# A decoder kernel: in its second attention, units' copies ahead of the squares, the entries' keys joined to the heads' keys, and the output projection moved next to the values

## The chip, the cores and the metric

The kernel runs on one core of a Trainium2 chip. One launch computes the whole two-layer decoder. The metric is the device time of the launch in microseconds (us).

The engines have short names here: PE multiplies matrices (PEld is its weight load), DVE is the vector engine, ACT the scalar engine with its activation functions, POOL is GpSimd, and SP issues the transfers. Each has its own instruction queue and works in that order; semaphores join the queues.

## The reference

Six parts follow one another: attention, cross attention and a mixture of experts for each of two layers. The change lies in the fourth, the second layer's attention, and in one transfer of the third. The fourth, cut to what matters (4 turns of 256 rows, 16 heads of 128 columns, after the kernel's shapes; `entries` are 64 rows for each turn, each a weighted sum of 4 rows):

```python
q = rope(rmsnorm((x @ Wq + bq) by heads, qn_w), pos)
w_cmp = softmax((x @ Wcmp + bcmp) by groups of 4)
entries = sum over 4 of w_cmp * x                      # 64 rows
ck = rope(rmsnorm(entries @ Wk + bk, kn_w), block_ends)
cv = entries @ Wv + bv
sc = where(causal, q @ ck.T * scale, NEG)              # 64 columns for each row
tv, ti = top_k(sc, 8)
ctx_sparse = softmax over the eight, times cv[ti]
lk, lv = rope(rmsnorm(x @ Wlk + blk, kn_w), pos), x @ Wlv + blv
sl = where(band of 128, q @ lk.T * scale, NEG)
ctx_local = softmax(sl) @ lv
out = ((ctx_sparse + ctx_local) * 0.5) @ Wo + bo
x = layernorm(x + out)
```

## The kernel before

Each of the six parts is one function, and a barrier of all engines stands between two parts. `ffn` is the third and the sixth part, `attn1` the fourth.

`attn1` works through 4 turns of 256 rows, here called batches (`b`), in slots. A batch has 24 slots (`NTASK`): slots 0 and 1 of each three compute the scores of a head, the third has none. `head_of(n)` says which head. In every slot PE also projects one unit: four heads' queries or keys, or values, of 128 rows (`unit_of`: two of q, two of k, two of v, so six units, or six slots, serve four heads). I call three slots a triple and six a pair: triple A projects q, q, k, triple B projects k, v, v.

A unit of q or k then goes through a chain: DVE adds the bias (`bias_in`, L1907), ACT squares it (`squares`, L1792), DVE sums the squares (`norm_in`, L1914 to L1916), POOL takes the root (`unit_at`, L2074), DVE scales (`unit_normed`, L1923), POOL rotates (`rotated_at`, L1618 to L1622), PE transposes it through a bank of PSUM (`turn`, L1671), and ACT copies it out (`turned`, L1808) to `qT` or `kT`. A head goes from PE (`scores`, L1720 to L1724) to DVE (`maxima`, L1966 to L1978), ACT (`heads`, L1837 to L1842), DVE (`normalise`, L1985 to L1989) and back to PE, which turns its probabilities ("l", copied by L1813). A pair of heads also has a sparse part, which goes through POOL and DVE and is turned as "x" (copied by L1817). `values` (L1738 to L1740) multiplies by v, ACT copies the context (L1878), and `project_out` (L1752) adds to the output.

All that is turned shares two banks in a fixed order, which `ring(slot)` writes out: in a slot the units first, then "l", then "x". Turn number n waits until turn n-2 has been copied out. So where a slot turns a unit, an "l" and an "x", the "x" waits for the copy of the unit.

The order of work on an engine is the order of the loop over slots in its block. What belongs to an earlier slot is found by its lag: `pair_behind(slot, 7)` is the pair of heads whose `project_out` comes seven slots after. In each batch's slots 11 to 18 the entries of the next batch are made between the rest (`entry_weights`, `entry_sums`, `entries`), and their keys are copied to `ckT`.

At the start of `attn1`, SP loads the biases, tables and gains (`load_attn1_rows`, 10 transfers into the region `side`), then the weights of the next part. In `ffn` that region holds the gate and up weights.

## Time and profile before

| | |
|---|---|
| device time, median of 3 runs | 1891.97 us (1886.1 to 1893.27) |
| profiled execution, its own time | 1889.87 us |
| its span in the trace | 1888.3 us |
| PE busy over the span | 1609.7 us (85%) |
| DVE busy | 1118.4 us (59%) |
| POOL busy | 771.8 us (41%) |
| ACT busy | 721.7 us (38%) |

The profiled execution's own time is 1.57 us over its span: that lies around the first and the last instruction. Shares are means over six parts with different limits, so a change in one part is read from that part's stretch: `attn1` lies from about 960 us to 1565 us.

### The profile page before, as it was taken

What the parts mean: (1) busy time and instruction counts of PE and PEld (TensorE: products, weight loads), DVE (VectorE), ACT (ScalarE), POOL (GpSimd) and SP (SyncE); (2) the same over time, 40 slices, a digit from 0 to 9 for tenths busy, and PEclk for the clock granted to TensorE, in tenths of its full rate; (3) what the DMA queues carried; (4) which work ended last, traced back from release to release, by engine and by line L of the source; (5) the groups of instructions that cost most, each with busy time, mean ns of one, the idle gap of its engine ahead of it and who ended that gap; (6) DMA issues with size and microseconds to landing.
All of it is one profiled execution on the core that took longest, in us unless ns stands there. A gap on an engine that the chain in (4) does not pass through costs nothing. (4 is left out here: it accounts for less than half of the span.)

```text
span 1888.3 us, 24205 instructions
## 1 busy us (share of the span) xinstructions
PE 1609.7 (85%) x7591; PEld 1179.5 (62%) x7626; DVE 1118.4 (59%) x2878; ACT 721.7 (38%) x1736; POOL 771.8 (41%) x901
## 2 busy tenths in 40 slices
PE   8899588988898986899967888788888887869997
PEld 7788377767777775465634566566566566734745
DVE  4887478888887874433235666656666745533231
ACT  4556265656565662211013344344334333311010
POOL 4984346565555543001024454554554532200101
PEclk9999799999999997999978999989999998779999
DMA  9334552232222302500030000000000004000000
GB/s 311 147 157 179 238 231 90 90 112 112 90 90 112 112 23 79 213 1 0 0 135 1 1 1 1 1 1 1 1 1 1 1 1 147 1 1 0 1 0 23
DMA packets 37134, 127.71 MB, mean 68 GB/s; under 512 B 6064, under 2 KB 22704, under 8 KB 24336
## 3 DMA queue, kind: packets, MB, share of 16 engines
q1 hardware_dynamic: 37008, 126.17, 17.8%
q8 instruction: 62, 1.02, 0.2%
q14 instruction: 64, 0.52, 0.1%
HBM read 104.14 MB, written 22.02 MB: 67 GB/s over the span
## 5 line engine op out<-in xcount | busy, mean ns | idle before, releaser
L126 POOL TENSOR_TENSOR x_and_work<-x_and_work 128x512 f32<-128x512 f32 x20 | 22.4, 1122 | 484.2 <-DVE x_and_work L118 483.6
L1646 PE MATMUL ps<-big,x_and_work 128*128 128x512 f32 x384 | 205.4, 662 | 4.4 <-DVE x_and_work L1933 4.4
L1671 PE MATMUL ps<-consts,x_and_work 128*128 128x128 f32 x532 | 87.3, 286 | 96.9 <-DVE x_and_work L1989 43.5
L1444 POOL TENSOR_TENSOR x_and_work<-x_and_work,consts 128x4 f32<-128x4 f32 x88 | 89.5, 1022 | 178.2 <-DVE x_and_work L1325 177.6
L1671 PEld LDWEIGHTS ps<-consts,x_and_work 128*128 128x128 f32 x532 | 62.5, 145 | 139.0 <-DVE x_and_work L1989 60.8
L684 PE MATMUL ps<-x_and_work,side 128*128 128x512 f32 (+1 forms) x272 | 135.2, 621 | 7.6 <-DVE x_and_work L887 7.6
L783 ACT ACTIVATE x_and_work<-ps 128x512 f32<-128x512 f32 (+1 forms) x68 | 40.5, 597 | 256.2 <-PE ps L684 256.2
L885 DVE TENSOR_TENSOR x_and_work<-ps,x_and_work 128x512 f32<-128x512 f32 (+1 forms) x66 | 45.6, 691 | 148.3 <-PE ps L702 76.0
L690 PE MATMUL ps<-x_and_work,side 128*128 128x512 f32 (+1 forms) x272 | 129.0, 597 | 0.0
L710 PE MATMUL ps<-big,x_and_work 128*128 128x256 f32 (+1 forms) x544 | 125.5, 388 | 0.0
L1121 PE MATMUL ps<-ring,xq 128*128 128x512 f32 x384 | 119.2, 442 | 7.2 <-issue 5.9
L710 PEld LDWEIGHTS ps<-big,x_and_work 128*128 128x128 f32 (+1 forms) x544 | 101.9, 192 | 22.0 <-issue 9.1
L1646 PEld LDWEIGHTS ps<-big,x_and_work 128*128 128x128 f32 x384 | 74.0, 214 | 59.7 <-issue 54.3
L2074 POOL TENSOR_TENSOR big<-big,consts 128x4 f32<-128x4 f32 x64 | 64.9, 1014 | 100.6 <-DVE big L1916 79.0
L1208 PE MATMUL ps<-wproj,cq 128*128 128x256 f32 x512 | 80.4, 301 | 25.4 <-POOL cq L1468 25.2
L1618 POOL TENSOR_TENSOR x_and_work<-x_and_work,side 128x256 f32<-128x256 f32 (+1 forms) x68 | 42.0, 618 | 134.8 <-DVE x_and_work L1923 134.8
L1363 DVE TENSOR_TENSOR x_and_work<-x_and_work 128x512 f32<-128x512 f32 (+1 forms) x96 | 90.5, 943 | 7.5 <-issue 0.4
L690 PEld LDWEIGHTS ps<-x_and_work,side 128*128 128x128 f32 (+1 forms) x272 | 51.7, 190 | 68.2 <-issue 68.2
L684 PEld LDWEIGHTS ps<-x_and_work,side 128*128 128x128 f32 (+1 forms) x272 | 51.8, 195 | 65.8 <-issue 54.6
L1208 PEld LDWEIGHTS ps<-wproj,cq 128*128 128x128 f32 x512 | 67.2, 195 | 36.8 <-POOL cq L1468 35.8
L1236 ACT ACTIVATE x_and_work<-ps 128x512 f32<-128x512 f32 x88 | 52.6, 597 | 94.1 <-PE ps L1121 66.5
L1121 PEld LDWEIGHTS ps<-ring,xq 128*128 128x128 f32 x384 | 74.4, 198 | 21.5 <-issue 6.1
(325 smaller groups left out, 4178.7 us busy)
## 6 DMA issues: line engine op xcount, KB each, us to landing
ring<-blocks SPq DMA_DIRECT2D x48, 1024.0 KB, 5.0
blocks<-ring SPq DMA_DIRECT2D x20, 1024.0 KB, 3.9
wproj<-blocks SPq DMA_DIRECT2D x8, 1024.0 KB, 12.4
side<-in_f_wg SPq DMA_DIRECT2D x2, 2112.0 KB, 9.4
side<-in_f_wu SPq DMA_DIRECT2D x2, 2112.0 KB, 11.1
big<-in_b_wproj SPq DMA_DIRECT2D x1, 4096.0 KB, 29.0
big<-in_f_wd SPq DMA_DIRECT2D x2, 2048.0 KB, 16.5
big<-in_b_wq SPq DMA_DIRECT2D x1, 2048.0 KB, 13.1
```

What stands on the lines that cost most here:

```text
L684: last = nc.tensor.matmul(ps[0:m, c % 2, :], wg[:, k, c * P:c * P + m], xT[:, k, :], start=k == 0, stop=k == HC - 1)
L690: last = nc.tensor.matmul(ps[0:m, 2 + c % 2, :], wu[:, k, c * P:c * P + m], xT[:, k, :], start=k == 0, stop=k == HC - 1)
L710: last = nc.tensor.matmul(ps[:, 6 + t // 2, (t % 2) * H:(t % 2 + 1) * H], hT[0:m, c, t * P:(t + 1) * P], wd[0:m, c, :], start=c == 0, stop ...
L885: after(nc.vector.tensor_tensor(gu[0:m, c % 2, :], ps[0:m, 2 + c % 2, :], sg[0:m, c % 2, :], ALU.mult))
L1121: last = nc.tensor.matmul(bank, xq[:, j, k * S + t * P:k * S + (t + 1) * P], block[:, place % RING, part, k, :], start=k == part == 0, sto ...
L1208: last = nc.tensor.matmul(ps[:, 6, t * H:(t + 1) * H], cq[:, pair % 2, i, t * P:(t + 1) * P], wproj[:, c // 4, part, c % 4, :], start=Fals ...
L1236: nc.scalar.activation(sq[:, i % 2, :], ps[:, BANK[n % 3], :], ACT.Square).then_inc(sq_ready, 1)
L1363: nc.vector.tensor_tensor(rows, rows, sums.unsqueeze(2).to_broadcast(rows.shape), ALU.mult).then_inc(pn_ready, 1)
L1444: nc.gpsimd.tensor_tensor(rr[:, i % 2, :], ss[:, i % 2, :], g.minus_half[0:P, 0:HG], ALU.pow).then_inc(rr_ready, 1)
L1646: last = nc.tensor.matmul(ps[:, PJ_BANK[u % 2], :], xT[:, b % 2, c, t * P:(t + 1) * P], wt[:, c, cols], start=c == 0, stop=c == HC - 1)
L1671: last = nc.tensor.transpose(ps[:, BANK[n % 2], a * P:(a + 1) * P], tile, ident)
L2074: nc.gpsimd.tensor_tensor(rr[:, i % 2, :], ss[:, i % 2, :], g.minus_half[:, 0:HG], ALU.pow).then_inc(rr_ready, 1)
```

## The change

Five edits, four of them in `attn1`:

- The entries' keys have no tile of their own any more. `kT` is 64 columns wider for each head, and the entries' keys stand in front of the head's keys. ACT writes them to the four heads of buffer 0 in one copy, and copies them to buffer 1 with one more instruction per batch (`entries_again`, in slot 1, after the "l" copy). PE waits for this (`ck_ready`) at head 4. The scores of a head are then three matmuls in place of five: the mask, the first 128 queries with 192 columns, the other 128 with 320. The columns in the PSUM bank are in another order, so the mask and what DVE and ACT read move too.
- In slots without scores, ACT copies a turned unit (and the batch's turned rows, and the entries' keys) ahead of `squares`; before, it copied all that is turned after `squares`.
- `project_out` has lag 6 in place of 7: it moves from the slot without scores to the second slot with scores, ahead of that slot's "l" turn. `add_x` and `norm` come one slot earlier with it, and there is one slot less.
- `load_attn1_rows` moves from the start of `attn1` to the end of `ffn`'s queue of SP in the first layer, behind a wait for the last product of gate and up (`h_ready`).
- The mask constants are laid out anew, in the same number of columns.

```diff
 def ffn(nc, g, pre, layer, load, load_behind=None):
...
                 load(sp)
+                sp.wait_ge(h_ready, HB * FC)
+                load_behind(sp)
...
-    qT, kT, v = w.f32(2, HG, S), w.f32(2, HG, S), w.f32(2, NT, HG * P)
+    qT, kT, v = w.f32(2, HG, S), w.f32(2, HG, NC + S), w.f32(2, NT, HG * P)
...
-    NSLOT = B * NTASK + 8
+    NSLOT = B * NTASK + 7
...
             def scores(b, n):
...
                 if h == 0:
                     pe.wait_ge(ring_out, place[b, "c", 0] + 1)
+                if h == 4:
+                    pe.wait_ge(ck_ready, b + 1)
...
                 nc.tensor.matmul(bank, identb, g.mask_sparse, start=True, stop=False)
-                nc.tensor.matmul(bank[:, 0:P], q[:, 0:P], kk[:, 0:P], start=False, stop=False)
-                nc.tensor.matmul(bank[:, 384:448], q[:, 0:P], cc, start=False, stop=False)
-                nc.tensor.matmul(bank[:, P:384], q[:, P:S], kk, start=False, stop=False)
-                nc.tensor.matmul(bank[:, 448:512], q[:, P:S], cc, start=False, stop=True).then_inc(sc_ps, 1)
+                nc.tensor.matmul(bank[:, 0:NC + P], q[:, 0:P], kk[:, 0:NC + P], start=False, stop=False)
+                nc.tensor.matmul(bank[:, NC + P:512], q[:, P:S], kk, start=False, stop=True).then_inc(sc_ps, 1)
...
-                bm, m = pair_behind(slot, 7)
+                bm, m = pair_behind(slot, 6)
                 if bm is not None:
                     project_out(bm, m)
...
                 elif kind == "c":
-                    ins = nc.scalar.activation(ckT[:, b % 2, :], bank[:, 0:NC], ACT.Copy, scale=gain[:, 1:2])
+                    if b:
+                        act.wait_ge(sc_ps, b * NH - 4)
+                    ins = nc.scalar.activation(kT[:, 0, :, 0:NC], bank[:, 0:NC].unsqueeze(1).to_broadcast([P, HG, NC]),
+                                               ACT.Copy, scale=gain[:, 1:2])
...
+            def entries_again(b):
+                if b:
+                    act.wait_ge(sc_ps, b * NH)
+                act.wait_ge(ring_out, place[b, "c", 0] + 1)
+                nc.scalar.activation(kT[:, 1, :, 0:NC], kT[:, 0, :, 0:NC], ACT.Copy).then_inc(ck_ready, 1)
...
                 bu, u = unit_behind(slot, 0)
+                first = [e for e in ring(slot) if slot % 3 == 2 and e[1] in "tuc"]
+                for e in first:
+                    turned(e)
                 if bu is not None and unit_of(u)[0] != "v":
                     squares(bu, u)
                 for e in ring(slot):
-                    turned(e)
+                    if e not in first:
+                        turned(e)
+                if b is not None and n == 1:
+                    entries_again(b)
...
         def load_in_attn1(sp):
-            load_attn1_rows(sp)
             load_xattn1(sp)
```

How the order moves on PE in the second and third slot of a triple A (slots 1 and 2 of the third batch). Before, from the scores of the second head (L1720 to L1724) over its projection (L1646), the turn of an "l" (L1671, 3 tiles), the next projection, `project_out` (L1752) and the turns of a unit, an "l" and an "x" (L1671, 9 tiles):

```order
L1720 MATMUL ps<-consts_52 128x512
L1721 MATMUL ps<-x_and_work_49 128x128
L1722 MATMUL ps<-x_and_work_49 128x64
L1723 MATMUL ps<-x_and_work_49 128x256
L1724 MATMUL ps<-x_and_work_49 128x64
L1646 MATMUL ps<-big_50,x_and_work_49 128x512 x2
L1671 MATMUL ps<-consts_52,x_and_work_49 128x128 x3
L1646 MATMUL ps<-big_50,x_and_work_49 128x512 x2
L1752 MATMUL ps<-big_50,x_and_work_49 128x256 x4
L1671 MATMUL ps<-consts_52,x_and_work_49 128x128 x9
```

PE at the same place in the changed kernel, whose lines are a few higher (scores L1726 to L1728, project L1650, `project_out` L1756, turns L1675):

```order
L1726 MATMUL ps<-consts_52 128x512
L1727 MATMUL ps<-x_and_work_49 128x192
L1728 MATMUL ps<-x_and_work_49 128x320
L1650 MATMUL ps<-big_50,x_and_work_49 128x512 x2
L1756 MATMUL ps<-big_50,x_and_work_49 128x256 x4
L1675 MATMUL ps<-consts_52,x_and_work_49 128x128 x3
L1650 MATMUL ps<-big_50,x_and_work_49 128x512 x2
L1675 MATMUL ps<-consts_52,x_and_work_49 128x128 x9
```

`project_out` now stands ahead of the first "l" turn, between the scores and the turns behind them, and the slot without scores has the projection and the turns alone; the scores have two matmuls fewer.

ACT in the same two slots before: `squares` (L1792) and the "l" copy (L1813) of slot 1, then in slot 2 `squares`, the copies of the unit (L1808), the "l" and the "x" (L1817):

```order
L1792 ACTIVATE x_and_work_49<-x_and_work_49 128x512
L1813 ACTIVATE big_50<-ps 128x384
L1792 ACTIVATE x_and_work_49<-x_and_work_49 128x512
L1808 ACTIVATE x_and_work_49<-ps,side_51 128x4x128
L1813 ACTIVATE big_50<-ps 128x384
L1817 ACTIVATE x_and_work_49<-ps 128x256
```

ACT there in the changed kernel (`squares` L1796, unit L1816, "l" L1821, "x" L1825, `entries_again` L1833, which only this slot of a batch has):

```order
L1796 ACTIVATE x_and_work_49<-x_and_work_49 128x512
L1821 ACTIVATE big_50<-ps 128x384
L1833 ACTIVATE x_and_work_49<-x_and_work_49 128x4x64
L1816 ACTIVATE x_and_work_49<-ps,side_51 128x4x128
L1796 ACTIVATE x_and_work_49<-x_and_work_49 128x512
L1821 ACTIVATE big_50<-ps 128x384
L1825 ACTIVATE x_and_work_49<-ps 128x256
```

The unit's copy changed places with `squares`; the other copies stay behind it.

## Rows read from the trace of the kernel before

**Rows 1.** Busy time by stretch (PEclk is the granted clock's share of full speed):

```profile
1282.80:1299.30 16.50, 13.31 (x63) 9.30 (x62) 11.20 (x39) 6.78 (x19) 7.40 (x12) 1.00 0.00 0
1299.30:1316.20 16.90, 15.99 (x71) 11.08 (x71) 10.45 (x38) 7.04 (x20) 10.01 (x17) 0.90 0.00 1
```

**Rows 2.** Waits in total over `attn1`, 960 to 1560 us (total, times, longest):

```profile
PE ps L1671 <- DVE x_and_work L1989: 43.5, 35, 3.5
PE ps L1671 <- ACT x_and_work L1808: 37.3, 26, 2.4
```

**Rows 3.** Timeline of PE, one pair (start, length, line; idle and releaser in brackets):

```profile
1282.80 0.38 PE L1720 MATMUL ps<-consts 128*128 128x512 bf16 x1
1283.02 0.38 PE L1721 MATMUL ps<-x_and_work 128*128 128x128 f32 x2
...
1284.06 1.94 PE L1646 MATMUL ps<-big,x_and_work 128*128 128x512 f32 x4
1285.84 0.59 PE L1738 MATMUL ps<-x_and_work,big 128*128 128x256 f32 x2
...
1289.27 1.94 PE L1646 MATMUL ps<-big,x_and_work 128*128 128x512 f32 x4
1291.99 0.55 PE L1671 MATMUL ps<-consts,x_and_work 128*128 128x128 f32 x3 [0.79 <-DVE x_and_work L1989]
...
1294.10 1.89 PE L1752 MATMUL ps<-big,x_and_work 128*128 128x256 f32 x8
...
1299.10 0.41 PE L1671 MATMUL ps<-consts,x_and_work 128*128 128x128 f32 x2 [2.35 <-ACT x_and_work L1808]
...
1300.96 3.27 PE L1646 MATMUL ps<-big,x_and_work 128*128 128x512 f32 x4
...
1316.21 0.38 PE L1720 MATMUL ps<-consts 128*128 128x512 bf16 x1
```

**Rows 4.** Timeline of DVE in the same pair:

```profile
1295.48 0.35 DVE L1989 TENSOR_SCALAR x_and_work<-x_and_work,big 128x256 f32<-128x256 f32 x1
1296.02 1.10 DVE L1923 TENSOR_TENSOR x_and_work<-x_and_work,big 128x512 f32<-128x512 f32 x1 [0.19 <-POOL big L2074]
1299.18 0.29 DVE L1916 TENSOR_SCALAR big<-big 128x4 f32<-128x4 f32 x1
...
1308.14 0.29 DVE L1966 TENSOR_REDUCE big<-ps 128x1 f32<-128x128 f32 x1 [1.55 <-PE ps L1724]
```

**Rows 5.** Timeline of ACT in the same pair:

```profile
1298.29 0.67 ACT L1808 ACTIVATE x_and_work<-ps,side 128x512 f32<-128x512 f32 x1
...
1302.70 0.37 ACT L1837 ACTIVATE x_and_work<-ps,big 128x128 f32<-128x128 f32 x1 [0.32 <-DVE x_and_work L1974]
...
1304.99 0.63 ACT L1792 ACTIVATE x_and_work<-x_and_work 128x512 f32<-128x512 f32 x1 [1.22 <-DVE x_and_work L1907]
```

**Rows 6.** Timeline of POOL in the same pair:

```profile
1294.14 0.73 POOL L1622 TENSOR_TENSOR x_and_work<-x_and_work 128x256 f32<-128x256 f32 x1
...
1295.96 0.61 POOL L2116 TENSOR_TENSOR x_and_work<-x_and_work,big 128x256 f32<-128x256 f32 x1
...
1312.81 0.76 POOL L1622 TENSOR_TENSOR x_and_work<-x_and_work 128x256 f32<-128x256 f32 x1
```

**Rows 7.** All 64 `unit_normed` of the launch (ns shortest/median/longest, first and last start):

```profile
L1923 DVE TENSOR_TENSOR x_and_work<-x_and_work,big x64: 679/685/1101, 979.2 to 1519.6; 128x512 f32<-128x512 f32 x64
```

**Rows 8.** Timeline of PE where the next batch's entries are made:

```profile
1230.72 0.66 PE L1671 MATMUL ps<-consts,x_and_work 128*128 128x128 f32 x2 [1.92 <-ACT x_and_work L1808]
```

**Rows 9.** Timeline, all engines, from the end of `ffn` to the first entries:

```profile
923.92 0.68 DVE L882 TENSOR_TENSOR x_and_work<-ps,x_and_work 64x512 f32<-64x512 f32 x1 [2.12 <-PE ps L690]
...
964.39 2.55 PE L1646 MATMUL ps<-big,x_and_work 128*128 128x512 f32 x4
...
969.55 0.29 DVE L1889 TENSOR_TENSOR side<-side 128x128 f32<-128x128 f32 x1 [12.63 <-DMA side<-in_d_bo]
...
972.21 0.68 DVE L1907 TENSOR_TENSOR x_and_work<-ps,side 128x512 f32<-128x512 f32 x1
```

More of the change, by code:

```diff
@@ L586, with ffn @@
 HS = HT * P
-def ffn(nc, g, pre, layer, load):
+def ffn(nc, g, pre, layer, load, load_behind=None):
     ps, w = g.ps, Carve(g.work)
@@ L1518, in attn1 @@
     var_ready, xbo_ready, room_free = g.sems("d_var d_xbo d_room")
+    (ck_ready,) = g.sems("d_ck")
     xT = w.f32(2, HC, S)
@@ L1535, in attn1 @@
     cks, csqr, crot = w.f32(P), w.f32(P), w.f32(2, P // 2)
-    ckT = w.f32(2, NC)
     w = Carve(g.big, AT_D + 17152)
@@ L1711, in scores @@
                 h = head_of(n)
-                q, kk, cc = qT[:, h // 4 % 2, h % 4, :], kT[:, h // 4 % 2, h % 4, :], ckT[:, b % 2, :]
+                q, kk = qT[:, h // 4 % 2, h % 4, :], kT[:, h // 4 % 2, h % 4, :]
                 if h % 4 == 0:
@@ L1806, in turned @@
                         act.wait_ge(sc_ps, b * NH + 4 * (k - 1))
-                    dst = (qT if what == "q" else kT)[:, k % 2, :, t * P:(t + 1) * P]
+                    first = t * P + (0 if what == "q" else NC)
+                    dst = (qT if what == "q" else kT)[:, k % 2, :, first:first + P]
                     ins = nc.scalar.activation(dst, bank.rearrange("p (h s) -> p h s", h=HG), ACT.Copy,
@@ L1836, in heads @@
                     act.wait_ge(ring_ps, turns + 1)
-                nc.scalar.activation(pr[:, h % 2, 0:P], ps[:, h % 2, 0:P], ACT.Exp,
+                nc.scalar.activation(pr[:, h % 2, 0:P], ps[:, h % 2, NC:NC + P], ACT.Exp,
                                      bias=nmx[:, h % 2, 0:1], accum_out=rs[:, h % 2, 0:1])
-                nc.scalar.activation(pr[:, h % 2, P:384], ps[:, h % 2, P:384], ACT.Exp,
+                nc.scalar.activation(pr[:, h % 2, P:384], ps[:, h % 2, 2 * NC + P:512], ACT.Exp,
                                      bias=nmx[:, h % 2, 1:2], accum_out=rs[:, h % 2, 1:2])
                 dst = spx[:, h // 2 % 2, :].rearrange("p (t i c) -> p t i c", t=NT, i=2)[:, :, h % 2, :]
-                nc.scalar.activation(dst, ps[:, h % 2, 384:512].rearrange("p (t c) -> p t c", t=NT),
+                nc.scalar.activation(dst, ps[:, h % 2, 0:384].rearrange("p (t c) -> p t c", t=NT)[:, :, 0:NC],
                                      ACT.Copy).then_inc(p_ready, 1)
@@ L1965, in maxima @@
                 dve.wait_ge(sc_ps, b * NH + h + 1)
-                nc.vector.tensor_reduce(nmx[:, h % 2, 0:1], ps[:, h % 2, 0:P], AX_X, ALU.max, negate=True)
-                nc.vector.tensor_reduce(nmx[:, h % 2, 1:2], ps[:, h % 2, P:384], AX_X, ALU.max, negate=True)
+                nc.vector.tensor_reduce(nmx[:, h % 2, 0:1], ps[:, h % 2, NC:NC + P], AX_X, ALU.max, negate=True)
+                nc.vector.tensor_reduce(nmx[:, h % 2, 1:2], ps[:, h % 2, 2 * NC + P:512], AX_X, ALU.max, negate=True)
                 for t in range(NT):
                     last = nc.vector.max(v8[:, m % 2, 2 * t + h % 2, :],
-                                         ps[:, h % 2, 384 + t * NC:384 + (t + 1) * NC])
+                                         ps[:, h % 2, t * 3 * NC:(t * 3 + 1) * NC])
                 after(last)
@@ L1974, in maxima @@
                     last = nc.vector.match_replace(rep[:, m % 2, a:a + NC], v8[:, m % 2, 2 * t + h % 2, :],
-                                                   ps[:, h % 2, 384 + t * NC:384 + (t + 1) * NC], 2 * NEG)
+                                                   ps[:, h % 2, t * 3 * NC:(t * 3 + 1) * NC], 2 * NEG)
                 if h % 2:
@@ L2064, in _ @@
                     spread_entries(b)
-                bm, m = pair_behind(slot, 8)
+                bm, m = pair_behind(slot, 7)
                 if bm is not None and m == NPAIR - 1:
@@ L2155, in _ @@
                     sparse_out(bm, m)
-                bm, m = pair_behind(slot, 9)
+                bm, m = pair_behind(slot, 8)
                 if bm is not None and m == NPAIR - 1:
@@ L2612, in build @@
         g.identb, g.tri, g.onesb = cb[:, 0:P], cb[:, P:2 * P], cb[:, 2 * P:3 * P]
-        g.zerosb = cb[:, 4 * P:5 * P]
-        g.mask_causal, g.mask_sparse = cb[:, 5 * P:7 * P], cb[:, 3 * P + 384:3 * P + 384 + 512]
+        g.zerosb = cb[:, 5 * P:6 * P]
+        g.mask_causal, g.mask_sparse = cb[:, 3 * P:5 * P], cb[:, 6 * P:6 * P + 512]
         g.condT2 = cc.f32(HC, B * P)
@@ L2764, in build @@
         part(lambda: xattn0(nc, g, load_in_xattn0))
-        part(lambda: ffn(nc, g, "c_", 0, load_in_ffn0))
+        part(lambda: ffn(nc, g, "c_", 0, load_in_ffn0, load_attn1_rows))
         part(lambda: attn1(nc, g, load_in_attn1))
@@ L2797, in host_layout @@
     sparse = [np.where(4 * c + 3 <= q + t * P, 0, NEG) for t in range(NT)]
-    constb = np.concatenate([np.eye(P), tri, np.ones((P, P)), causal, np.zeros((P, P)), causal,
-                             causal, band, causal] + sparse, 1)
+    constb = np.concatenate([np.eye(P), tri, np.ones((P, P)), causal, causal, np.zeros((P, P)),
+                             sparse[0], causal, sparse[1], band, causal], 1)
     z["constb"] = bf16_bits(constb, constb.shape[1])
```

## The prediction

> **What bounds the kernel now.** Four views, in this order. First the busy time by stretch: in a pair of triples from the third batch, PE is busy 13.31 of 16.50 us in triple A and 15.99 of 16.90 in triple B, the other engines far less [rows 1]. PE is what the stage is made of, and it stands still in A for 3.2 us. B looks full, but its granted clock is 0.90: part of it ran at 1.2 GHz in place of 2.4. Second, the waits in total: PE's turns wait 43.5 us for DVE's `normalise` and 37.3 us for ACT's unit copy [rows 2]. Third, the timeline of PE, for where this happens. In A the first "l" turn waits 0.79 us, and the "x" turn 2.35 us for the unit copy in front of it [rows 3]. The clock falls right behind that idle stretch: the first projection of B takes 3.27 us where the same line takes 1.94 in A [rows 3]. The pair is 33.41 us long, from scores at 1282.80 to scores at 1316.21 [rows 3].
>
> Fourth, the other engines, for what PE would meet if it didn't wait. DVE's work of triple A ends at 1299.47 (L1916 [rows 4]), 0.37 us after PE's last turn of A has begun. So DVE is as late as PE in A, and the idle stretch of PE is not all to be had. In B it is the other way round: ACT's `squares` wait 1.22 us [rows 5] for a bias that waits for the slow projection, and DVE then waits 1.55 us for scores [rows 4].
>
> The stage has sixteen pairs, after the loop. Three (one in each of the first three batches) also make the next batch's entries; the last has hardly any projections.
>
> **The change part by part.**
>
> *Start.* DVE begins `attn1` with a wait of 12.63 us for the rows, until 969.55 [rows 9]. In the changed kernel they are issued when the last product of gate and up is written, at 924.60 (923.92 and 0.68 [rows 9]): 45 us earlier, so DVE finds them there. The next limit is PE: its first projection ends at 966.94 (964.39 and 2.55), and its bias was added at 972.21 [rows 9]. That is 5.3 us; the chain behind it is DVE's and POOL's and moves along. The next part's weights go out earlier and nobody waits for them. I take 5.0. Bounds: 3, if PE's clock stays low longer, and the 5.3.
>
> *Joined keys.* A head's scores take 1.26 us now (1282.80 to 1284.06), 0.22 of it the mask (to 1283.02) [rows 3]. No row shows 192 or 320 columns. A projection passes 512 columns twice in 1.78 us (1284.06 to 1285.84), so 512 columns cost 0.89, and the new scores 0.22 + 0.89 = 1.11. That is 0.15 saved for a head, 0.6 for a pair; the bounds are 0 and that. The Trainium skill speaks against even this: "TensorE: Matmul & The Clock Gate", section "Step-by-step: what each phase is for", says that throughput is purely the number of columns, which stays 512 here. By it the saving would be 0, and a pair some 0.3 us longer than I make it. The extra copy of the entries' keys is one ACT instruction per batch in a slot where ACT has idle time; hidden, since PE asks for it at head 4 only; uncovered it would be less than the unit copy's 0.67 [rows 5], 2.7 us for four.
>
> *Order of `project_out` and of the unit copy.* These two I cost together, by laying out one new pair from its first scores (time 0 is 1282.80). PE in A: scores to 1.11, project to 2.89, values 2.16 (1285.84 to 1288.01, which is the next projection's 1289.27 less 1.26) to 5.05, scores to 6.16, project to 7.94, then `project_out`, 1.89, to 9.83 [rows 3]. DVE's chain from the second head's scores is 0.3 ahead of before, twice 0.15. The first "l" was ready just before 1291.99, which is 9.2 less 0.3, so it no longer waits. Its turn (0.55) ends at 10.4, the project at 12.2. The unit's rotation ended at 1294.87 [rows 6], now 11.8: no wait. The second "l" was ready at 1295.83 [rows 4], now 12.7, when the unit's turn is done. The "x" needs POOL's 1296.57 [rows 6], now 13.5, and the unit's copy, which no longer stands behind `squares`: turned at 12.5, copied in 0.67 [rows 5] by 13.25. So the "x" turn starts at 13.5 where it started at 16.3 (1299.10 [rows 3]), and B's scores right behind it, at 13.75.
>
> But DVE's work of A ends at 16.67 less 0.3 = 16.4, so it begins B's first maxima there. ACT's exponentials of the sparse part, which follow DVE and POOL, ended at 1302.38, 0.32 ahead of the head's [rows 5]; now 19.3. The head took 1.07, from 1302.70 to 1303.77, which is 1304.99 less the wait of 1.22 [rows 5]; now it is done at 20.35. `squares` then start at once, at full clock the bias is long there: 20.35 where it was 22.19, 1.85 us won. From `squares` to the end of `norm_in` it is 1.6 (1304.99 to 1306.59, which is 1308.14 less the wait of 1.55 [rows 4, 5]), so the second head's maxima start at 21.95 where they started at 25.34: 3.4 won, the wait of 1.55 included, as PE's scores are done by 20.4. From those maxima to the rotation of the last key unit it is 5.43 (1308.14 to 1313.57 [rows 4, 6]): 27.4. Turn, copy and "x" turn add 0.45, 0.77 and 0.35: the next pair starts at 28.95.
>
> *What to add.* With less idle time DVE and POOL meet more often. One `unit_normed` of this pair took 1.10 us with POOL active under it (from 1295.96) [rows 4, 6], where the median of all 64 is 0.685 [rows 7]. I allow two more such meetings on the chain, 0.8: a pair of 29.75, 3.65 saved.
>
> Both ends of a pair: PE's own work is 13.31 + 15.99 [rows 1], less 1.33 for the slow projection (3.27 less 1.94 [rows 3]) and 0.6 for the scores, 27.4, if nothing else ever waits; and 31.3, if the low clock stays in B (1.33, and some 0.3 for its scores).
>
> *Pairs with entries.* Their "x" waits 1.92 us for the same copy [rows 8]; behind it B follows as above, where 3.65 less 1.85 is left, 1.8. I take 3.7, the same as a regular pair. Inside them DVE makes the entries' sums and PE still stands idle for some us: `project_out` only moves this idle time.
>
> *The sum.* Fifteen pairs at 3.65 to 3.7 are 55; the start 5; the last pair 0.6: 61 us. `add_x`, one slot earlier, falls to a slot where DVE has no `norm_in`; I give it nothing (if that cover were gone, three operations of the size of L882's 0.68 [rows 9], 2 us per batch). The profiled execution took 1889.87 us, 1.57 over its span; 1889.9 less 61 is 1829. The median of the runs shown is 2.1 us above the profiled one, which I leave aside: **1829 us**.
>
> **The rivals.**
>
> *The low clock stays in the pairs.* My layout leaves PE some 0.5 us of idle time in A, where 0.79 and 2.35 stood [rows 3], and some 1.3 in B, before the last key unit and the last "x". Only the 2.35 had a low clock behind it, the 0.79 had none [rows 1, 3]: that speaks against it. But the 1.3 in B lie close together. A pair would be 31.3: 15 times 2.1, and 5.6, is 37 us: 1853.
>
> *DVE and POOL hold each other up.* All four `unit_normed` at 1.10, and the two `normalise` per triple as often, would add about 1.3 to the 0.8 I allow: a pair of 31.0, 15 times 2.4 and 5.6, 42 us: 1848. For it speaks the 1.10 [rows 4]; against it the median of 0.685 [rows 7]. The Trainium skill, "SBUF — State Buffer", section "Who interferes with whom", calls the port pair of these two an exclusive lock; by that rule such meetings grow as the stage gets denser, and the time would be this one or longer. The trace agrees in the one row of 1.10.
>
> *PE becomes the bound.* If POOL's and DVE's chains overlap better than I laid them out, a pair falls to 27.4: 15 times 6.0 and 5.6, 96 us: 1794.
>
> *DVE takes over the wait.* If maxima, heads and `normalise` lose what ACT's new order gives, only the start and about 1 us per pair remain: 20 us, 1869. DVE's idle time of 1.55 in B speaks against it [rows 4].
>
> *Slower.* ACT is in order: with the unit's copy ahead of `squares`, a late rotation on POOL holds `squares`, `norm_in` and all that DVE has behind it. In slot 2 of A the rotation ended at 1294.87, and the copy began at 1298.29, right behind `squares` of 0.63 [rows 5, 6]. So `squares` began at 1297.7, 2.8 us after the rotation; less a turn and a copy, 1.1, the unit has 1.7 to spare. From the point where POOL is over 1.7 us later, each further us costs one in each of 15 pairs; it would have to be 5.5 us late in every pair to eat the gain. POOL is busy 7.40 of 16.50 us in A [rows 1], so I see no such lateness.
>
> **How the numbers follow.** My forecast gets 0.50, the low clock 0.17, DVE and POOL 0.15, PE as the bound 0.07, DVE's wait 0.08, slower 0.03. With the pair open by 0.9 us to either side and the start by 2 us, the likeliest case spans 1814 to 1844. To leave out no more than 2 in 10, the range goes up beyond the low clock's case and down halfway to PE's: 1800 to 1862. A measurement of this kernel tells some 0.5% (9 us) from no change: faster 0.93, within it 0.04, slower 0.03.
>
> **What would show it.** In the changed profile: DVE's first wait in `attn1` gone, and the bias of the first unit about 5 us earlier; L1808's successor no longer among PE's waits in slot 2 of A, and the wait for `normalise` down to a third; pairs of 29 to 30 us at a granted clock near 1.00; scores of a head at 1.1 us. I am wrong if pairs stay over 31 us: then either the clock row of B still shows 0.90, or `unit_normed` and `normalise` are longer than before, or `squares` wait for the turn of a unit.

## The result, and the profile after

The changed kernel takes **1825.98 us** (median, 1824.62 to 1828.26), the kernel before 1892.4 us beside it: a ratio of 0.9657 [0.9634, 0.968]. The forecast was 1829 us. The profiled execution took 1824.62 us, its span is 1823.0 us.

Laid against the trace of before, `attn1` itself gives 59 us of the 65 us by which the span fell: 6.0 from its first work on PE to its first scores (41.2 before, 35.2 after; counted to the matmul behind the mask, since the mask's record is missing in some traces), 52.8 in the fifteen pairs (523.6, then 470.8), 0.5 in the last pair and what is behind it (33.4, then 32.9). The remaining 5.8 us lie in the two parts behind `attn1` (323.3, then 317.4), whose code did not change; the last experiments are about them.

Line numbers moved. L1726 to L1728 are now the scores, L1650 `project`, L1756 `project_out`, L1675 `turn`, L1796 `squares`, L1816 the unit's copy, L2010 the end of `normalise`, L1944 `unit_normed`, L1928 and L1922 the bias of q or k and of v, L2137 the end of the sparse part on POOL.

First the two triples of a regular pair of the third batch, busy time by stretch (PE, PEld, DVE, ACT, POOL, then PE's granted clock), which answer to [rows 1]:

```profile
1250.55:1264.40 13.85, 13.35 (x57) 8.80 (x55) 9.73 (x37) 6.21 (x19) 5.44 (x8) 1.00 0.00 0
1264.40:1279.90 15.50, 14.00 (x63) 9.26 (x63) 11.94 (x42) 7.35 (x21) 12.38 (x20) 1.00 0.00 1
```

A is 2.65 us shorter, with as much work on PE; B is 1.4 us shorter, and its clock is 1.00 where it was 0.90. PE's timeline of the same pair shows why (start, length, line, idle and releaser in brackets); it answers to [rows 3]:

```profile
1250.56 0.38 PE L1726 MATMUL ps<-consts 128*128 128x512 bf16 x1
1250.77 0.49 PE L1727 MATMUL ps<-x_and_work 128*128 128x192 f32 x2
1251.10 0.70 PE L1728 MATMUL ps<-x_and_work 128*128 128x320 f32 x2
1251.64 1.88 PE L1650 MATMUL ps<-big,x_and_work 128*128 128x512 f32 x4
...
1263.21 0.55 PE L1675 MATMUL ps<-consts,x_and_work 128*128 128x128 f32 x3 [0.31 <-DVE x_and_work L2010]
1263.95 0.44 PE L1675 MATMUL ps<-consts,x_and_work 128*128 128x128 f32 x2 [0.19 <-POOL x_and_work L2137]
1264.22 0.38 PE L1726 MATMUL ps<-consts 128*128 128x512 bf16 x1
...
1272.76 1.99 PE L1756 MATMUL ps<-big,x_and_work 128*128 128x256 f32 x8 [0.17 <-ACT x_and_work L1899]
...
1277.99 0.66 PE L1675 MATMUL ps<-consts,x_and_work 128*128 128x128 f32 x4 [0.69 <-POOL x_and_work L1626]
1279.28 0.77 PE L1675 MATMUL ps<-consts,x_and_work 128*128 128x128 f32 x5 [0.64 <-DVE x_and_work L2010]
1279.88 0.38 PE L1726 MATMUL ps<-consts 128*128 128x512 bf16 x1
```

The "x" turn waits 0.19 us, for POOL, where it waited 2.35 us for the unit's copy. All of PE's idle time in the pair is 2.0 us, in five pieces, none over 0.7. The pair is 29.32 us, from 1250.56 to 1279.88.

ACT in the same pair, which answers to [rows 5]:

```profile
1262.94 0.69 ACT L1816 ACTIVATE x_and_work<-ps,side 128x512 f32<-128x512 f32 x1 [1.12 <-PE ps L1675]
...
1269.52 0.63 ACT L1876 ACTIVATE x_and_work<-x_and_work 128x512 f32<-128x512 f32 x1 [3.17 <-POOL x_and_work L2126]
1270.06 0.35 ACT L1852 ACTIVATE x_and_work<-ps,big 128x128 f32<-128x128 f32 x1
...
1271.01 0.64 ACT L1796 ACTIVATE x_and_work<-x_and_work 128x512 f32<-128x512 f32 x1
1271.53 0.69 ACT L1816 ACTIVATE x_and_work<-ps,side 128x512 f32<-128x512 f32 x1
```

The unit's copy (1262.94) now follows its turn, and `squares` of B's middle unit (1271.01) follow the head at once: the bias they need was added from 1268.94 on, and was done by 1269.62. DVE, which answers to [rows 4]:

```profile
1263.35 1.09 DVE L1944 TENSOR_TENSOR x_and_work<-x_and_work,big 128x512 f32<-128x512 f32 x1 [0.19 <-POOL big L2095]
...
1268.07 0.95 DVE L1944 TENSOR_TENSOR x_and_work<-x_and_work,big 128x512 f32<-128x512 f32 x1
1268.94 0.68 DVE L1928 TENSOR_TENSOR x_and_work<-ps,side 128x512 f32<-128x512 f32 x1
1271.68 0.69 DVE L1935 TENSOR_REDUCE big<-x_and_work 128x4 f32<-128x512 f32 x1 [2.06 <-ACT x_and_work L1796]
1272.44 0.17 DVE L1937 TENSOR_SCALAR big<-big 128x4 f32<-128x4 f32 x1
1272.52 0.28 DVE L1987 TENSOR_REDUCE big<-ps 128x1 f32<-128x128 f32 x1
...
1279.75 0.67 DVE L2032 TENSOR_TENSOR x_and_work<-ps,x_and_work 128x512 f32<-128x512 f32 x1
```

DVE's idle stretch in B has moved: it no longer waits for scores but, 2.06 us, for `squares`, that is for ACT behind the sparse exponentials (1269.52), which waited for POOL. As these rows read, that chain sets the length of B now; no run tries it. DVE's last row is `add_x`, in its new slot.

The waits in total over the stage, 940 to 1520 us (total, times, longest), beside [rows 2]:

```profile
PE ps L1675 <- DVE x_and_work L2010: 30.7, 26, 4.3
PE ps L1675 <- POOL x_and_work L1626: 19.9, 22, 4.1
```

The wait for the unit's copy, 37.3 us before, is down to 2.3; the one for `normalise` fell from 43.5 to 30.7 us, and one for POOL's rotation, 8.9 us before, grew to 19.9.

The start of `attn1`, PE and DVE, which answers to [rows 9]:

```profile
960.53 0.29 DVE L1910 TENSOR_TENSOR side<-side 128x128 f32<-128x128 f32 x1 [3.83 <-PEq L2777]
...
964.17 3.76 PE L1650 MATMUL ps<-big,x_and_work 128*128 128x512 f32 x7
...
966.76 0.69 DVE L1928 TENSOR_TENSOR x_and_work<-ps,side 128x512 f32<-128x512 f32 x1 [0.84 <-PE ps L1650]
```

DVE's first instruction is at 960.53 in place of 969.55, the first bias at 966.76 in place of 972.21.

### The profile page after: what moved, and what is told of

The parts are those of the page before. It is cut to its first block and busy times, and to the rows that moved or that the text cites. A ratio compares the mean times of both kernels' runs of the same rounds, so it can differ in the third digit from the quotient of the medians.

```text
span 1823.0 us, 23738 instructions
## 1 busy us (share of the span) xinstructions
PE 1579.4 (87%) x7370; PEld 1139.7 (63%) x7370; DVE 1116.0 (61%) x2878; ACT 723.4 (40%) x1740; POOL 776.0 (43%) x901
## 5 line engine op out<-in xcount | busy, mean ns | idle before, releaser
L126 POOL TENSOR_TENSOR x_and_work<-x_and_work 128x512 f32<-128x512 f32 x20 | 22.5, 1124 | 481.0 <-DVE x_and_work L118 480.4
L1650 PE MATMUL ps<-big,x_and_work 128*128 128x512 f32 x384 | 188.1, 614 | 0.0
L1675 PE MATMUL ps<-consts,x_and_work 128*128 128x128 f32 x532 | 91.4, 294 | 63.2 <-DVE x_and_work L2010 30.7
L1675 PEld LDWEIGHTS ps<-consts,x_and_work 128*128 128x128 f32 x532 | 62.8, 147 | 112.1 <-POOL x_and_work L1626 47.1
L1650 PEld LDWEIGHTS ps<-big,x_and_work 128*128 128x128 f32 x384 | 73.6, 199 | 59.3 <-issue 50.0
L1211 PEld LDWEIGHTS ps<-wproj,cq 128*128 128x128 f32 x512 | 66.6, 193 | 36.4 <-POOL cq L1471 35.4
L1467 POOL TENSOR_TENSOR x_and_work<-x_and_work 128x512 f32<-128x512 bf16 x64 | 74.6, 1166 | 28.7 <-DVE x_and_work L1502 28.7
```

What stands on the lines that cost most here:

```text
L1211: last = nc.tensor.matmul(ps[:, 6, t * H:(t + 1) * H], cq[:, pair % 2, i, t * P:(t + 1) * P], wproj[:, c // 4, part, c % 4, :], start=Fals ...
L1467: nc.gpsimd.tensor_tensor(sp[:, pair % 2, :], ybf[:, pair % 2, :], mbf[:, pair % 2, :], ALU.add)
L1650: last = nc.tensor.matmul(ps[:, PJ_BANK[u % 2], :], xT[:, b % 2, c, t * P:(t + 1) * P], wt[:, c, cols], start=c == 0, stop=c == HC - 1)
L1675: last = nc.tensor.transpose(ps[:, BANK[n % 2], a * P:(a + 1) * P], tile, ident)
```

## The experiments

All kernels in one table. "Pairs" are the fifteen pairs, "start" is from `attn1`'s first work on PE to its first scores, "later" the two parts behind it; these three are from the profiled execution.

| kernel | median us | ratio to before | start | pairs | later |
|---|---|---|---|---|---|
| before | 1892.4 | | 41.2 | 523.6 | 323.3 |
| changed | 1825.98 | 0.9657 [0.9634, 0.968] | 35.2 | 470.8 | 317.4 |
| changed, old copy order | 1862.43 | 0.9848 [0.9834, 0.9862] | 35.4 | 508.3 | 314.3 |
| changed, old project_out | 1851.06 | 0.9789 [0.9767, 0.9812] | 35.5 | 491.2 | 323.4 |
| changed, old loading of rows | 1831.21 | 0.9691 [0.9669, 0.9713] | 40.1 | 469.8 | 317.3 |
| changed, old keys | 1841.02 | 0.9739 [0.9726, 0.9752] | 35.3 | 478.2 | 323.0 |
| changed, only add_x and norm late | 1841.8 | 0.9733 [0.9711, 0.9756] | 35.4 | 479.1 | 323.0 |
| changed, only project_out late | 1839.79 | 0.9723 [0.9699, 0.9747] | 35.5 | 477.4 | 323.5 |
| before, new copy order alone | 1857.59 | 0.981 [0.9785, 0.9835] | 41.6 | 496.9 | 317.3 |
| changed, entries' sums spread | 1823.94 | 0.9648 [0.9623, 0.9672] | 35.3 | 471.0 | 317.3 |
| changed, three idle operations | 1827.65 | 0.9662 [0.9643, 0.968] | 35.5 | 469.5 | 315.0 |
| changed, five idle operations | 1835.55 | 0.9682 [0.9665, 0.9698] | 35.5 | 469.6 | 323.4 |
| changed, eight idle operations | 1832.98 | 0.9691 [0.9672, 0.9709] | 35.5 | 469.6 | 317.4 |

### The copy order undone (x_old_copy)

```diff
-                first = [e for e in ring(slot) if slot % 3 == 2 and e[1] in "tuc"]
-                for e in first:
-                    turned(e)
                 if bu is not None and unit_of(u)[0] != "v":
                     squares(bu, u)
                 for e in ring(slot):
-                    if e not in first:
-                        turned(e)
+                    turned(e)
```

> The changed kernel with one edit undone: ACT copies turned units behind the squares again. My layout: the x turn of each triple A waits for the unit copy again, some 2.4 us longer, the granted clock falls behind it in triple B, and a pair grows from 29.3 to 32 to 33 us; 15 pairs, so 1866 to 1881 us (near 1872). Rival, that DVE sets the pair anyway and the copy order only moved the wait: a pair grows by 1 us or less, 1841 us or less, and triple B keeps a clock of 1.00.

1862.43 us, 36.5 more than the changed kernel: just below my interval, and far from the rival. In the trace the fifteen pairs are 37.5 us longer, and the later parts 3.1 shorter. A regular pair of the third batch (1266.4 to 1298.2 us), PE where triple B begins:

```profile
1282.26 0.66 PE L1675 MATMUL ps<-consts,x_and_work 128*128 128x128 f32 x2 [2.67 <-ACT x_and_work L1816]
1283.14 0.85 PE L1727 MATMUL ps<-x_and_work 128*128 128x192 f32 x2 [0.22 <-issue]
```

and triple B by stretch:

```profile
1282.70:1298.20 15.50, 14.83 (x63) 10.55 (x63) 10.51 (x38) 6.89 (x19) 9.84 (x16) 0.92 0.00 1
```

The wait for the unit's copy is back, 2.67 us, with the low clock right behind it (0.92 in the triple; a matmul of 192 columns, recorded as two passes, takes 0.85 us here and 0.49 at the full clock). This edit is the largest part of the gain, and it takes the low clock with it.

### The copy order alone, in the kernel before (o_copy)

The same lines, added to the kernel before.

> The kernel before with the copy order alone. Theory 1: the copy order takes ACT's copy of a unit out of the chain to the next pair also with five matmuls and the old output projection; a regular pair comes to about 30.5 us (30.1 with the old output projection, 0.4 more with the old keys), the second pair of a batch stays near 35: 25 us out of the stage, 1866 us (1858 to 1870). Rival: its worth is the 36 us that it cost to take it out of the changed kernel: 1856 or below. Second rival: alone it gives little, since the next wait is right behind it: 1880 or above.

1857.59 us, 35 less than before: 26.7 in the pairs, as theory 1 laid out (25), regular pairs 30.4 to 30.6 us. The median is 8 below my figure and just below my interval; 6 of that are the later parts, 317.3 in this trace. So the order is worth 27 us in the pairs alone and 37 with the other edits there. Nearly all of the difference, 10.6 us, lies in the second pair of the second, third and fourth batch: with the order alone these three take 37.2, 34.4 and 34.2 us, 1.7 more in sum than before, while with the other edits there the order saves 8.9 in them. They are the pairs in which `norm` lies, which the next experiments move.

### The output projection's place undone (x_old_po)

```diff
-    NSLOT = B * NTASK + 7
+    NSLOT = B * NTASK + 8
...
-                bm, m = pair_behind(slot, 6)
+                bm, m = pair_behind(slot, 7)
                 if bm is not None:
                     project_out(bm, m)
...
-                bm, m = pair_behind(slot, 7)
+                bm, m = pair_behind(slot, 8)
                 if bm is not None and m == NPAIR - 1:
                     add_x(bm)
...
-                bm, m = pair_behind(slot, 8)
+                bm, m = pair_behind(slot, 9)
                 if bm is not None and m == NPAIR - 1:
                     norm(bm)
```

> The changed kernel with one edit undone: project_out at lag 7 again, in the slot without scores. My layout: the l turn of slot 1 waits some 0.8 us again, but in slot 2 the x turn is no later than 0.7 us, and in slot 5 project_out lies over the wait for the last key unit's rotation; DVE, which begins triple B's first maxima after its own work of A, gives most of it back. A pair grows by 0 to 0.7 us: 1826 to 1837 us, near 1831. Rival, that the move is worth as much as the copy order: a pair of 31 us or more, 1850 us or more.

1851.06 us (1844.92 to 1856.57; the profiled one is the longest of four): the rival's number. Regular pairs are 30.1 us, 0.8 longer, just over the 0 to 0.7 that I had laid out and not the 31 of the rival. But the second pair of the second, third and fourth batch, in which `add_x` and POOL's `norm` of the batch before lie, takes 36.7, 34.3 and 35.7 us where the changed kernel has 30.4 to 30.6. The next two kernels separate the two moves.

### Only add_x and norm in their old slot (n_addx), only project_out (n_po7)

The second of these has the hunk on `project_out` from above and nothing else, the first the hunks on `add_x` and `norm`.

> The changed kernel with the output projection where the change put it, and only the last addition and norm of a batch (DVE's add_x, POOL's norm) one slot later, where they stood before. Theory 1: in the run with the whole move undone, the second pair of each batch took 34.3 to 36.7 us against 30.4 to 30.6, because add_x and norm then stand ahead of the first maxima and the first rotation of a pair; so their slot alone costs 4 to 5.5 us in three places: 1838 to 1843 us (up to 6 more if the later parts take their longer length). Rival: what was lost there is the price of the output projection's place, and the slot of add_x and norm is covered as the prediction said: 1824 to 1829.

> The counterpart: the output projection back in the slot behind the values', add_x and norm where the change put them. Theory 1: regular pairs 30.1 us (0.8 longer, 12 of them, as in the run with the whole move undone), the second pair of a batch 31 or below: 1834 to 1838 us (up to 6 more with the longer later parts). Rival: the second pairs stay at 34 to 37: 1847 or more.

With only `add_x` and `norm` late, regular pairs stay at 29.3 us, and the three second pairs take 33.9, 34.1 and 33.2: 9.7 us in three places (8.3 over the fifteen pairs). With only `project_out` late, regular pairs take 30.0 to 30.2 and the second pairs 31.0 to 31.5: 6.6 us in all. Theory 1 was right in kind, but its first price was too high: 3.2 us a place where it said 4 to 5.5. The first median lies in its range, and the second a little above, only with the longer later parts, which it had allowed for (5.5 and 6.0 us in these traces). What makes the place dear is POOL, here in the first kernel's second pair of the second batch (1155 to 1189 us):

```profile
1168.20 0.61 POOL L2137 TENSOR_TENSOR x_and_work<-x_and_work,big 128x256 f32<-128x256 f32 x1
1168.77 1.49 POOL L126 TENSOR_TENSOR x_and_work<-x_and_work,big 128x512 f32<-128x512 f32 x1
1170.22 0.69 POOL L127 TENSOR_TENSOR big<-big,consts 128x2 f32<-128x2 f32 x1
1171.06 1.04 POOL L129 TENSOR_TENSOR x_and_work<-x_and_work,big 128x512 f32<-128x512 f32 x1
1172.06 0.64 POOL L1622 TENSOR_TENSOR x_and_work<-x_and_work,side 128x256 f32<-128x256 f32 x1
...
1175.26 1.63 POOL L2126 TENSOR_TENSOR x_and_work<-x_and_work,big 128x256 f32<-128x256 f32 x2
```

`norm` (L126 to L129) holds POOL for 3.3 us, without a wait behind the sparse part (L2137), and the rotation (L1622) and the next sparse part (L2126) start that much later. ACT's exponentials of the sparse part (L1876) then wait 5.65 us for L2126, where they wait 3.17 in the regular pair above, and PE pays 8 us on, behind ACT:

```profile
1180.16 3.48 PE L1756 MATMUL ps<-big,x_and_work 128*128 128x256 f32 x8 [2.35 <-ACT x_and_work L1899]
```

The projection takes 3.48 us behind that wait, 1.89 otherwise: the clock fell as well. In the changed kernel the same three operations lie one slot earlier, behind an idle stretch of POOL. A second pair is still 1.2 us longer than a regular one there (30.5 and 29.3), and PE waits 1.16 us in it for the rotation behind `norm`, a wait that the regular pair does not have:

```profile
1286.21 1.01 POOL L2095 TENSOR_TENSOR big<-big,consts 128x4 f32<-128x4 f32 x1 [4.26 <-DVE big L1937]
1287.19 1.04 POOL L126 TENSOR_TENSOR x_and_work<-x_and_work,big 128x512 f32<-128x512 f32 x1
...
1289.11 1.58 POOL L129 TENSOR_TENSOR x_and_work<-x_and_work,big 128x512 f32<-128x512 f32 x1
1290.66 0.64 POOL L1622 TENSOR_TENSOR x_and_work<-x_and_work,side 128x256 f32<-128x256 f32 x1
```

Late moves of both kinds cost 8.3 and 6.6 us; together they cost 20.4 in the pairs, 5.5 more than their sum. Which of their meetings makes those 5.5 was not tried.

### The rows loaded where they were (x_old_rows)

```diff
-                sp.wait_ge(h_ready, HB * FC)
-                load_behind(sp)
...
         def load_in_attn1(sp):
+            load_attn1_rows(sp)
             load_xattn1(sp)
```

> The changed kernel with one edit undone: the biases and tables are loaded at the start of the second attention again. DVE's wait of about 12.6 us returns and the first scores come 5 to 6 us later: 1831 to 1832 us. Rival, that the start's chain has slack elsewhere (PE's low clock there): 2 us or less, 1828 us or less.

1831.21 us (1828.6 to 1840.61), 5.2 more, and the first scores come 40.07 us after the first work, 4.85 later than in the changed kernel. DVE's wait is back:

```profile
973.26 0.29 DVE L1907 TENSOR_TENSOR side<-side 128x128 f32<-128x128 f32 x1 [12.91 <-DMA side<-in_d_bo]
```

The pairs are the same (469.8 and 470.8).

### Five matmuls for the scores (x_old_keys)

The kernel before with the copy order, the output projection and the loading of the changed kernel:

```diff
-                nc.tensor.matmul(bank[:, 0:NC + P], q[:, 0:P], kk[:, 0:NC + P], start=False, stop=False)
-                nc.tensor.matmul(bank[:, NC + P:512], q[:, P:S], kk, start=False, stop=True).then_inc(sc_ps, 1)
+                nc.tensor.matmul(bank[:, 0:P], q[:, 0:P], kk[:, 0:P], start=False, stop=False)
+                nc.tensor.matmul(bank[:, 384:448], q[:, 0:P], cc, start=False, stop=False)
+                nc.tensor.matmul(bank[:, P:384], q[:, P:S], kk, start=False, stop=False)
+                nc.tensor.matmul(bank[:, 448:512], q[:, P:S], cc, start=False, stop=True).then_inc(sc_ps, 1)
```

> The changed kernel with one edit undone: five matmuls for a head's scores again, and the entries' keys in their own tile. My layout: 0.18 us more on PE for each head, of which the chain of a pair through DVE sees some two of four, 0.4 to 0.7 us a pair: 1832 to 1837 us. Rival, after the rule that throughput is the number of columns: no difference, 1826 us.

1841.02 us, 15 more. In the pairs it is 7.4 us, 0.4 in a regular pair, and 0.9 behind them, which is what I expected. The total lies 4 us above my interval: 5.6 us are the longer later parts of this trace, which I had not allowed for. One head's scores and the projection behind them:

```profile
1256.67 0.38 PE L1723 MATMUL ps<-consts 128*128 128x512 bf16 x1
1256.89 0.38 PE L1724 MATMUL ps<-x_and_work 128*128 128x128 f32 x2
1257.11 0.33 PE L1725 MATMUL ps<-x_and_work 128*128 128x64 f32 x2
1257.28 0.65 PE L1726 MATMUL ps<-x_and_work 128*128 128x256 f32 x2
1257.77 0.33 PE L1727 MATMUL ps<-x_and_work 128*128 128x64 f32 x2
1257.94 1.08 PE L1649 MATMUL ps<-big,x_and_work 128*128 128x512 f32 x2
```

From start to start, 64 columns take 0.17 us and 128 take 0.22: half the columns, three quarters of the time. The five take 1.27 us, the three of the changed kernel 1.08, for the same columns.

### The entries' sums spread over three slots (c_split)

```diff
-    T_SLOT, W_SLOT, E_SLOT, C_SLOT = 11, 12, 14, 18
+    T_SLOT, W_SLOT, E_SLOT, C_SLOT = 11, 12, 16, 20
...
                 if coming and n == W_SLOT + 1:
-                    entry_sums(b + 1)
+                    entry_weigh(b + 1)
+                if coming and n in (W_SLOT + 2, W_SLOT + 3):
+                    entry_sums(b + 1, range(n - W_SLOT - 2, n - W_SLOT - 1))
```

> A candidate: the changed kernel with the eight DVE operations that weigh and sum the next batch's entries (4.1 us in a row in slot 13, behind which TensorE stands idle for 3 to 4 us and then runs at 1.2 GHz) spread over slots 13, 14 and 15, and what follows them two slots later. Theory 1: an entry pair falls from 37.6 by 3 to 4.5 us, three of them: 1812 to 1818 us. Rival: DVE has no room in slots 14 and 15 either, the 4 us are only moved: 1823 or above.

1823.94 us (1821.35 to 1829.62), not to be told from the changed kernel. PE's idle stretch behind the sums, 4.29 us at 1203.67 in the changed kernel, is halved:

```profile
1205.42 0.96 PE L1675 MATMUL ps<-consts,x_and_work 128*128 128x128 f32 x5 [2.18 <-DVE x_and_work L2013]
...
1238.81 0.44 PE L1675 MATMUL ps<-consts,x_and_work 128*128 128x128 f32 x2 [1.50 <-POOL x_and_work L2143]
```

but the second row shows what took its place: a wait for POOL a pair later. Entry pairs fall from 37.8 to 36.3 us (means of three), the pairs behind them rise from 29.3 to 30.2, 30.2 and 31.3. The rival's number was right: the time was moved, not hidden. Its reason, that DVE has no room in the two slots behind, is not shown; the wait that came instead is for POOL.

### A later start of the next part (n_late3, n_late5, n_late8)

The later parts take 314 to 315, 317 or 323 us, with the same code. Three kernels delay their start, by three, five or eight operations:

```diff
+                if b == B - 1:
+                    for _ in range(3):
+                        nc.gpsimd.drain()
+                        nc.gpsimd.tensor_tensor(rot[:, 0, 0, :], rot[:, 0, 1, :], rot[:, 1, 1, :], ALU.mult)
                 norm_end(nc, g, r, mv, rstd, rows_of(g, b, NT), NT).then_inc(room_free, 1)
```

> The changed kernel with three idle multiplications of 128x256 on POOL (about 1.4 us together, estimated from the 0.3 to 0.4 us that such a step of the rotation takes) ahead of the last norm of the second attention: everything behind it starts that much later, nothing else changes. Theory 1: the length of the parts behind the stage is set by where their start falls between two steps of the granted clock. In the traces so far the low stretch at their start begins 0.9 to 1.2 us ahead of TensorE's first work where they take 317 us, and 1.7 to 2.3 us ahead where they take 323; a delay of 1.4 us makes it about 2.4, so 323 us there and 1826 + 1.4 + 5.8 = 1833 us. Rival: the two lengths have another cause, upstream in the stage; 317 us and 1827 to 1828 us.

The three operations took 2.50 us, not the 1.4 I had estimated (a rotation's step of this width takes 0.64 in the rows above and 0.73 to 0.76 in [rows 6], not 0.3 to 0.4), and the later parts 314.96: a length that I had not named, so the run fits neither number. Its 1827.65 us is the rival's, by another way: the later parts gave back all of the delay. Five operations put the start elsewhere:

> The changed kernel with five idle multiplications on POOL ahead of the last norm of the second attention, where three delayed the parts behind by 2.50 us and those parts then took 314.96 us in place of 317.44; five should delay them by about 4.2 us (estimated from 2.50 for three). Theory 1: how long those parts take follows from where their start lies against a change of the granted clock. In the traces it was 314 to 315 us where a low stretch began 3.5 to 4.0 us ahead of TensorE's first work there, 317 at 0.9 to 1.2 us, 323 at 1.7 to 2.3 us. After a delay of 4.2 us I expect the last of these, with TensorE at 1.2 GHz for some us about 28 and 45 us after the start, as in the traces of 323: 1826 + 4.2 + 5.8 = 1836 us. Rival: the delay was hidden behind something else in these parts, and more of it is hidden as it grows or none: 315 to 317 us, 1828 to 1830 us.

They delayed it by 4.24 us, and the later parts took 323.40 us; the median is 1835.55 where theory 1 said 1836. Two of the five executions, 1828.1 and 1830.36 us, lie at the rival's number. The low stretch began 5.3 us ahead, not 1.7 to 2.3: the length came, but not by the distance that theory 1 had named. The two stretches in which theory 1 expected the low clock, 28 and 44 us behind the start, with five operations:

```profile
1540.80:1546.80 6.00, 6.00 (x28) 5.24 (x28) 1.92 (x2) 1.16 (x2) 0.00 (x0) 0.72 0.00 0
1556.80:1566.80 10.00, 9.98 (x45) 8.83 (x46) 3.14 (x3) 1.94 (x3) 2.43 (x3) 0.66 0.01 2
```

and with three, 2.50 us of delay:

```profile
1539.10:1545.10 6.00, 6.00 (x33) 5.18 (x33) 4.28 (x5) 1.65 (x2) 0.00 (x0) 1.00 0.00 0
1555.10:1565.10 10.00, 10.00 (x62) 8.97 (x61) 8.12 (x13) 3.86 (x5) 0.23 (x1) 1.00 0.00 1
```

PE is busy all the time in both; at a granted clock of 0.72 and 0.66 it gets 28 and 45 matmuls done, at 1.00 it gets 33 and 62. The changed kernel has 1.00 in these two stretches, before has 0.72 and 0.66.

A third kernel has eight operations. Before three or eight had run, theory 1 had for eight a delay of 3.7 us, 317 us for the later parts and 1830 us; the rival had 1831 us if the parts keep 317, and 1835 or above if a delayed start is what makes them long. The delay was 6.81 us, the later parts took 317.41, and the median is 1832.98 us (1832.73 to 1835.1). The length is the one that theory 1 had named; the total is 1826 and the delay of 6.8. The low stretch began 7.8 us ahead, where I had expected about 1. The same two stretches:

```profile
1542.00:1548.00 6.00, 6.00 (x38) 5.49 (x38) 3.15 (x4) 1.58 (x2) 0.00 (x0) 1.00 0.00 0
1558.00:1568.00 10.00, 10.00 (x62) 8.96 (x61) 6.98 (x10) 4.36 (x5) 1.30 (x2) 1.00 0.01 2
```

With delays of 0, 2.50, 4.24 and 6.81 us the same code takes 317, 315, 323 and 317 us: neither a hidden delay nor a price of being late gives that order. So the length of these parts is decided by when they start, not by what the change did to them. The executions of one kernel may differ in it as well: the five of the kernel with five operations go from 1828.1 to 1837.81 us, but only one of them has a trace.

## Why the prediction was right, and where its terms were off

**What bounds the pair** was read rightly. The wait for the unit's copy was the cause of the idle stretch, and the low clock came behind it: undoing this edit alone brings both back.

**The layout of a new pair** held almost to the row. Forecast and measured from the pair's first scores: "x" turn 13.5 and 13.39, B's scores 13.75 and 13.66, `squares` in B 20.35 and 20.45, the second head's maxima 21.95 and 21.96, the next pair 28.95 and 29.32. The 0.8 us for two more meetings of DVE and POOL was too much: the last figure leaves 0.37, and one more `unit_normed` is lengthened in the pair (0.95 beside the 1.09 that was 1.10 [rows 4]). Over the whole stage 15 of 64 were lengthened before, and 22 now. So a regular pair saved 4.1 us rather than 3.65.

**The fifteen pairs** gave 52.8 where the sum had 55, since not all are regular: the first gained nothing (31.3, then 31.5; the granted clock over it was 0.81 before and 0.78 after), the last 2.5, and those with entries 2.6, 3.8 and 3.6, where I took 3.7. What I took from one pair for fifteen was 2 us too much in all.

**Start**: 6.0 for a forecast of 5.0, above both bounds (3 and 5.3). The bias came 5.45 us earlier in the trace, 5.2 against PE's first work, as worked out; the other 0.8 lie between it and the scores. Undone alone, the edit gives back 4.85. The granted clock over the start was 0.71 before and 0.79 after, which may be the rest; no run shows it.

**Scores**: 1.08 us where I had 1.11, so 0.18 saved for a head. The step that took two passes of 512 columns as the measure was nearly right. By "TensorE: Matmul & The Clock Gate" of the Trainium skill, section "Step-by-step: what each phase is for", the columns alone count. That would have kept 1.26, and the rows of five and three matmuls speak against it. The Trainium skill says in the same page, section "Back-to-back issue gap", that weight load and matmul together set the spacing. The 0.17 us for 64 columns agree with that; no run tells the two apart.

**`add_x` and `norm`** "one slot earlier, I give it nothing": the number came out, since the second pairs of the later batches saved 4.4, 4.3 and 3.9 us, like regular ones. The reason did not: I priced it as three DVE operations of 2 us and left out POOL's `norm`. That one is what counts, as the rows read: 3.3 us in front of a rotation, and 8.3 us over the stage if the two stay in the old slot (they were moved together, never one alone). In the kernel before, such a second pair was only 0.9 to 1.4 us longer than a regular one; with the copy order alone it is 3.7 to 6.6 us longer, so part of that price lay hidden behind the old waits. My sum, made from a regular pair without `add_x`, held for the second pairs only because the change moved it: that was luck.

**The rivals.** The low clock did not stay (granted clock 1.00 in both triples). PE did not become the bound: it still idles 2.0 us of a pair, for POOL, DVE and, 0.17 of it, ACT. DVE and POOL meet, but not in every operation. DVE does wait 2.06 us for `squares` now, but the pair is 4.1 us shorter all the same. The late rotation that would hold ACT did not come in this pair, though PE's wait for rotations grew from 8.9 to 19.9 us over the stage.

**The sign that did not come**: the wait for `normalise` was to fall to a third and fell from 43.5 to 30.7. Of the 30.7, 25.3 lie in five of the sixteen pairs, the first, the last and the three with entries, where 27.9 lay before; in the others it did fall to a third, from 15.7 to 5.4. The prediction itself had said that the idle time of the entries' pairs only moves, so this sign was taken too wide.

**What was not in it**: 5.8 us of the later parts. Without them the forecast of 61 us stands against 59.3.

## What to carry to other kernels

Where a program orders an engine's work, look for the instruction that stands in front of the one that is waited for, and price its wait with the low clock behind it: here moving a copy of 0.69 us ahead of a `squares` of 0.64 was worth 27 us alone and 37 with the other edits. A layout of one new period, engine by engine, got the period here to some 0.4 us; it is the irregular periods (first, last, those with extra work) that need their own rows. When an order is shifted by a slot, price every engine that the step touches in the old slot and in the new: the dear part was not DVE's `add_x` but POOL's `norm` behind it.

## What the runs showed of the hardware

Code that is not changed can take 315, 317 or 323 us by when it starts. In each of the thirteen traces a stretch at 1.2 GHz lies over the start of these parts. Where the granted clock rose to 2.4 GHz 2.8 to 3.4 us behind PE's first work there, they took 314 to 315 us (two traces); at 4.6 to 5.1 us 323 (six, before and five idle operations among them); at 5.7 to 5.9 us 317 (five, the changed kernel and eight idle operations among them). Where that stretch began sorts only eleven of them: 3.5 to 4.0 us ahead of PE's first work 314 to 315, 0.9 to 1.2 us 317, 1.7 to 2.3 us 323, but 5.3 us ahead, with five operations, 323, and 7.8 us ahead, with eight, 317. The order by the rise was read from the traces afterwards, and no run was made to test it.

A delay of 2.50 us made these parts 2.5 us shorter, one of 4.24 us made them 6 us longer, and one of 6.81 us left them as they were. The Trainium skill ("TensorE: Matmul & The Clock Gate", "What's actually happening") says that the throttle's window runs free and does not start with the kernel. The traces agree, by the distances above. So a difference of 6 us in this kernel's total can be a matter of phase alone, and an edit of that size has to be read from its own stage.

A `unit_normed`, with two operands in SBUF, takes 0.68 us alone and 0.95 to 1.10 where a sparse operation of POOL (L2126, L2137) runs beside it: 22 of 23 such meetings in the changed kernel's trace. Beside the last step of `norm` (L129) it took 0.68 all the same, three times. `bias_in`, with one operand in PSUM, takes 0.68 with or without POOL beside it.
